# State-space stage: norm moments taken in the prologue, output products a state later, two accumulator banks in the tail

## The edit

- The mean and variance of all 32 row tiles are taken by VectorE in the prologue (first 4 tiles, then 28 after the first convolution), the powers by GpSimd in two calls, the shifts by VectorE. In the loop VectorE's 4 statistics per unit, ScalarE's three small operations and GpSimd's power and shift go.
- `y0` moves from the end of state 1 to the middle of state 2, `y1` to `y3` one state later, VectorE's gating with them; a part of the convolution task `xc1` moves a place earlier, and ScalarE's reading of `xc0` too.
- Of the sums for the second norm (row scale), three small operations of GpSimd become two of VectorE; the power stays with GpSimd.
- In the tail the skip products and the sums of tiles 0 and 2 are issued ahead of the wait for tiles 1 and 3; the last weighted part is added by VectorE, not by a transfer; `o0`, `o1`, `g0`, `g1` alternate between the banks `fy` and `fx`.

```diff
-        EARLY = {2: ["f1"], 3: ["xc0.1"], 4: ["xc0.3"], 5: ["xc1.0"], 6: ["xc1.3"], 7: ["xc2.2"], 8: ["xc3.1"],
+        EARLY = {2: ["f1"], 3: ["xc0.1"], 4: ["xc0.3"], 5: ["xc1.1"], 6: ["xc1.3"], 7: ["xc2.2"], 8: ["xc3.1"],
                  10: ["dt.2", "dt.3"], 11: ["d2", "d3"], 13: ["z0"], 14: ["z3"], 15: ["r"]}
-        LATE = {1: ["y0", "f0"], 2: ["y1", "xc0.0"], 3: ["y2", "xc0.2"], 4: ["y3"], 5: ["xc1.1", "xc1.2"], 6: ["xc2.0", "xc2.1"],
+        LATE = {1: ["f0"], 2: ["xc0.0"], 3: ["y1", "xc0.2"], 4: ["y2", "xc1.0"], 5: ["y3", "xc1.2"], 6: ["xc2.0", "xc2.1"],
                 7: ["xc2.3", "xc3.0"], 8: ["xc3.2", "xc3.3"], 9: ["dt.0", "dt.1"], 10: ["d0", "d1"], 11: ["ct"], 12: ["o1"], 13: ["z1", "z2"],
                 14: ["g0", "g1"]}
-        BETWEEN = {12: ["o0"]}
+        BETWEEN = {2: ["y0"], 12: ["o0"]}
         MID_ACT = {1: ["norms"], 2: ["f1"], 10: ["dt"], 11: ["d2", "d3"], 13: ["z0"], 14: ["x1", "z2", "z3"]}
-        END_ACT = {0: ["moments"], 1: ["f0"], 4: ["xc0"], 5: ["own"], 6: ["xc1"], 7: ["xc2"], 8: ["silus"], 10: ["d0", "d1"],
+        END_ACT = {1: ["f0"], 5: ["own"], 6: ["xc1"], 7: ["xc2"], 8: ["silus"], 10: ["d0", "d1"],
...
-        NEXT_ACT = {3: ["gates"]}
+        NEXT_ACT = {3: ["gates"], 4: ["xc0"]}
...
-            def front_power(F, s):
-                pool.wait_ge(s_pv, lin(F, 1, 1))
-                pool.tensor_tensor(pw[s][:], pv[:], halfneg[:], ALU.pow).then_inc(s_rt, 1)
-                pool.wait_ge(s_rt, lin(F, 1, 1))
-                pool.tensor_tensor(nb[s][:], pw[s][:], neg[:].unsqueeze(2).broadcast_to([P, TJ, 2]), ALU.mult).then_inc(s_pw, 1)
+            def powers(t0, t1, nth):
+
+                pool.wait_ge(s_pv, nth)
+                pool.tensor_tensor(pw[:, :, t0:t1], pv[:, :, t0:t1], halfneg[:, :, t0:t1], ALU.pow).then_inc(s_rt, 1)
...
-            def rms(tile0, nth):
-
-                pool.wait_ge(s_mv2, nth(1))
-                pool.tensor_tensor(ms[:], mv2[:, :, 0], mv2[:, :, 0], ALU.mult).then_inc(s_ms, 1)
-                pool.wait_ge(s_ms, nth(3) + -2)
-                pool.tensor_tensor(ms[:], ms[:], eps_rms[:], ALU.add).then_inc(s_ms, 1)
-                pool.wait_ge(s_ms, nth(3) + -1)
-                pool.tensor_tensor(ms[:], ms[:], mv2[:, :, 1], ALU.add).then_inc(s_ms, 1)
-                pool.wait_ge(s_ms, nth(3))
-                pool.tensor_tensor(R2[:, bass.ds(tile0, TJ)], ms[:], halfneg[:, :, 0], ALU.pow).then_inc(s_rr, 1)
+            def rms_power(tile0, nth):
+
+                pool.wait_ge(s_ms, nth(2))
+                pool.tensor_tensor(R2[:, bass.ds(tile0, TJ)], ms[:], halfneg[:, 0, 0:TJ], ALU.pow).then_inc(s_rr, 1)
...
             F0 = (0, 0, None)
-            front_power(F0, 0)
+            powers(0, TJ, 1)
             for k in range(2):
                 pool.dma_start(acc[1][:, OFF[0]:TJ:2, :], part[:, k], accum_op=ALU.add).then_inc(s_add, 16)
                 pool.wait_ge(s_add, 16 * (k + 1))
             pool.wait_ge(s_xc, 1)
+            powers(TJ, TILES, 2)
...
-                            front_power(F, 1 - hf)
...
-            def moments(F):
-
-                act.wait_ge(s_mv, lin(F, 1, 1))
-                act.activation(neg[:], mv[:, :, 0], ACT.Copy, scale=-1.0)
-                act.activation(pv[:, :, 0], mv[:, :, 1], ACT.Copy, bias=EPS_LN)
-                act.activation(pv[:, :, 1], mv[:, :, 1], ACT.Copy, scale=1.0 + EPS_RMS, bias=EPS_LN * EPS_RMS).then_inc(s_pv, 1)
...
-                            act.wait_ge(s_pw, lin(F, 1, 1))
...
+            def moments(t0, t1):
+
+                for t in range(t0, t1):
+                    last = dve.bn_stats(st[:, t, :], H[:, t, :])
                 link(last, padded=True)
-                for j in range(TJ):
-                    last = dve.bn_aggr(mv[:, j, :], st[:, j, :])
-                last.then_inc(s_mv, 1)
+                for t in range(t0, t1):
+                    last = dve.bn_aggr(mv[:, t, :], st[:, t, :])
+                link(last)
+                dve.tensor_scalar(pv[:, 0, t0:t1], mv[:, t0:t1, 1], EPS_LN, None, ALU.add)
+                dve.tensor_scalar(pv[:, 1, t0:t1], mv[:, t0:t1, 1], 1.0 + EPS_RMS, EPS_LN * EPS_RMS, ALU.mult, ALU.add).then_inc(s_pv, 1)
+
+            def shifts(t0, t1, nth):
+
+                dve.wait_ge(s_rt, nth)
+                for k in range(2):
...
+            def mean_square(nth):
+
+                dve.wait_ge(s_mv2, nth(1))
+                dve.tensor_tensor(ms[:], mv2[:, :, 0], mv2[:, :, 0], ALU.mult).then_inc(s_ms, 1)
+                dve.wait_ge(s_ms, nth(2) + -1)
+                dve.scalar_tensor_tensor(out=ms[:], in0=ms[:], scalar=EPS_RMS, in1=mv2[:, :, 1],
+                                         op0=ALU.add, op1=ALU.add).then_inc(s_ms, 1)
...
+            dve.wait_ge(s_xr, 48)
+            moments(TJ, TILES)
...
+            shifts(TJ, TILES, 2)
...
-                        if n == 0:
-                            stats(i * TJ + (BT if hf == 0 else TJ))
-                        if 2 <= n < 2 + EC:
-                            gated(U, n - 2, 1 - hf)
+                        if 3 <= n < 3 + EC:
+                            gated(U, n - 3, 1 - hf)
...
+                            mean_square(lambda per_: lin(U, per_, per_))
...
+            dve.wait_ge(s_add, added_count(end, 0, 1))
+            dve.wait_ge(s_part, part_count(end, 0, OFF[-1]))
+            off = acc[1][:, OFF[0]:TJ:2, :]
+            dve.tensor_tensor(off, off, part[:, 0], ALU.add).then_inc(s_last, 1)
...
-            for half in range(2):
-                dve.wait_ge(s_full["Y"], y_end + 1 + half)
-                residual(half, fy, t_end).then_inc(s_free["Y"], 1)
-            dve.wait_ge(s_free["Y"], y_end + 2)
+            dve.wait_ge(s_full["Y"], y_end + 1)
+            residual(0, fy, t_end).then_inc(s_free["Y"], 1)
+            dve.wait_ge(s_full["X"], x_end + 1)
+            residual(1, fx, t_end).then_inc(s_free["X"], 1)
...
-            pe.wait_ge(s_acc, lin(end, NS * ND, 2 * ND))
-            pe.wait_ge(s_add, added_count(end, 0))
             pe.wait_ge(s_da, 2 * NB * NS * EC + EC)
             for c in range(EC):
-                output(dA[c], c, 1).then_inc(s_yl, 1)
+                pe.matmul(dA[c][:], diag_d[:, c, :], xc[1][:, c, :], start=True, stop=False)
+            pe.wait_ge(s_acc, lin(end, NS * ND, 2 * ND))
+            for c in range(EC):
+                for j in ON:
+                    pe.matmul(dA[c][:, j * P:(j + 1) * P], acc[1][:, j, c * P:(c + 1) * P], ident[:], start=False, stop=False)
+            pe.wait_ge(s_last, 1)
+            for c in range(EC):
+                for j in OFF:
+                    last = pe.matmul(dA[c][:, j * P:(j + 1) * P], acc[1][:, j, c * P:(c + 1) * P], ident[:],
+                                     start=False, stop=j == OFF[-1])
+                last.then_inc(s_yl, 1)
             pe.wait_ge(s_yg, EC)
-            y_end = len(FSEQ["Y"]) + 2 * NB * len(SEQ["Y"])
-            for q, name in enumerate(("o0", "o1", "g0", "g1", "r")):
-                pe.wait_ge(s_free["Y"], y_end + q)
+            for name, ps, b, before_, done in (("o0", fy, "Y", y_end, 0), ("o1", fx, "X", x_end, 0), ("g0", fy, "Y", y_end, 1),
+                                               ("g1", fx, "X", x_end, 1), ("r", fy, "Y", y_end, 2)):
+                pe.wait_ge(s_free[b], before_ + done)
                 if name == "g0":
                     pe.wait_ge(s_h1, 2 * NB + 1)
-                run(name, None, F0, 1, fy).then_inc(s_full["Y"], 1)
+                if name == "r":
+                    pe.wait_ge(s_free["X"], x_end + 2)
+                run(name, None, F0, 1, ps).then_inc(s_full[b], 1)
 
 
 def routing_phase(nc, io, per, tag, load_weights):
```

More of the change, by code:

```diff
@@ L154, in mamba_phase @@
         diag_d = m.sb("diag_d", [P, EC, P])
-        halfneg = m.sb("halfneg", [P, TJ, 2])
-        mv = m.sb("mv", [P, TJ, 2])
-        st = m.sb("st", [P, TJ, 6])
+        halfneg = m.sb("halfneg", [P, 2, TILES])
+        mv = m.sb("mv", [P, TILES, 2])
+        st = m.sb("st", [P, TILES, 6])
         pad = m.sb("pad", [P, 8])
[L159 to L162, removed]
+        pv = m.sb("pv", [P, 2, TILES])
+        pw = m.sb("pw", [P, 2, TILES])
+        nb = m.sb("nb", [P, 2, TILES])
         st2 = m.sb("st2", [P, TJ, 6])
@@ L165, in mamba_phase @@
         ms = m.sb("ms", [P, TJ])
-        eps_rms = m.sb("eps_rms", [P, TJ])
         x1 = m.sb("x1", [P, TJ, D])
@@ L197, in mamba_phase @@
         s_prep = m.sem("prepared")
-        s_mv = m.sem("moments")
         s_pv = m.sem("variance")
@@ L234, in mamba_phase @@
         s_yl = m.sem("last_y")
+        s_last = m.sem("last_sum")
         s_yg = m.sem("last_y_gated")
@@ L267, in mamba_phase @@
         ND, NO, ADDS = len(ON), len(OFF), NS - 1
+        x_end, y_end = (len(FSEQ[b]) + 2 * NB * len(SEQ[b]) for b in "XY")
         def count(name, U):
@@ L302, in mamba_phase @@
         N_PREP = 1 + EC + 7
-        PER_D = 2 * (2 + 2)
+        PER_D = 2 * 2
         SCANNED, TURNED, KEPT = EC, 8, 2 * NS
@@ L372, in _ @@
```

(77 more changed lines are left out.)

## What the kernel has to compute

```python
def mamba(x, W_in, conv_w, conv_b, W_xproj, W_dt, b_dt, A_log, D_skip, W_out):
    xm, z = jnp.split(x @ W_in.T, 2, axis=-1)
    xc = silu(causal_conv_4_taps(xm, conv_w) + conv_b)
    dt, Bm, Cm = jnp.split(xc @ W_xproj.T, [R, R + N], axis=-1)
    delta = jax.nn.softplus(dt @ W_dt.T + b_dt)
    dA = jnp.exp(delta[..., None] * -jnp.exp(A_log))        # (rows, 512, 16 states)
    dBx = delta[..., None] * Bm[:, :, None, :] * xc[..., None]
    ...                                                     # h = dA_t * h + dBx_t; y_t = sum over states of h * C_t
    y = (y + D_skip * xc) * jax.nn.silu(z)
    return y @ W_out.T
# layer: X = layernorm(x); x1 = X + mamba(rmsnorm(X)); then rmsnorm(x1), router logits, experts
```

## Where the time went without the edit

| | before |
|---|---|
| median of 3 (lowest to highest) | 2373.41 us (2373.22 to 2375.32) |
| profiled execution, its span | 2370.69 us, 2368.8 us |
| TensorE busy, share of the span | 1865.8 us, 79% |
| VectorE | 1642.5 us, 69% |
| ScalarE | 1224.2 us, 52% |
| GpSimd | 1325.7 us, 56% |
| granted TensorE clock, slices 1 to 20 of 40 | 88979797979797979759 |

### One profiled run, no edit

How to read it: one execution, slowest core, us unless ns; L and a number is a source line. 1 busy time by engine, 2 the same in 40 slices (tenths; PEclk the granted TensorE clock), 3 DMA queues, 4 the chain that set the end, 5 groups by cost and what they waited for, 6 DMA issues and landing times. The chain is left out here.

```text
span 2368.8 us, 35255 instructions
## 1 busy us (share of the span) xinstructions
PE 1865.8 (79%) x10204; PEld 1439.8 (61%) x10205; DVE 1642.5 (69%) x3035; ACT 1224.2 (52%) x2096; POOL 1325.7 (56%) x1000
## 2 busy tenths in 40 slices
PE   4887879797979797973999999637876784899970
PEld 1455555554555555552999999625654664799960
DVE  3898989898999898966444444256625997444438
ACT  3787878787878787853233223146613443111112
POOL 2888888888888887851333333246514320455532
PEclk8897979797979797975999999868988996899985
DMA  5344545454545454535111111141000004122225
GB/s 158 79 102 103 111 103 104 104 108 103 113 95 115 96 112 95 116 76 226 45 47 49 49 47 47 63 131 63 1 18 12 18 32 165 58 69 71 71 76 184
DMA packets 110385, 203.18 MB, mean 86 GB/s; under 512 B 12482, under 2 KB 49986, under 8 KB 109459
## 3 DMA queue, kind: packets, MB, share of 16 engines
q0 software_dynamic: 47088, 101.74, 20.2%
q1 hardware_dynamic: 63138, 99.67, 13.2%
HBM read 104.87 MB, written 32.01 MB: 58 GB/s over the span
## 5 line engine op out<-in xcount | busy, mean ns | idle before, releaser
L408 POOL TENSOR_TENSOR a_hs<-a_u,a_b_bc 128x1024 f32<-128x1024 f32 x259 | 644.7, 2713 | 36.8 <-DVE a_delta L766 32.9
L888 DVE TENSOR_TENSOR_SCAN a_hs<-a_dA,a_carry,a_hs 128x512 f32<-128x512 f32 x512 | 627.3, 1265 | 33.0 <-ACT a_dA L615 31.9
L1032 PE MATMUL a_h_ps<-k_ident,a_hs 128*128 128x128 f32 x2064 | 323.7, 301 | 129.1 <-DVE a_acc L818 86.0
L1032 PEld LDWEIGHTS a_h_ps<-k_ident,a_hs 128*128 128x128 f32 x2064 | 261.6, 155 | 257.4 <-issue 70.2
L615 ACT ACTIVATE a_dA<-a_delta,a_a_neg 128x512 f32<-128x512 f32 x512 | 347.3, 685 | 13.0 <-DVE a_hs L888 10.6
L630 ACT ACTIVATE a_part<-a_h_ps,a_c_tok 128x512 f32<-128x512 f32 x242 | 165.0, 682 | 118.0 <-PE a_h_ps L1032 103.7
L418 POOL DMA_DIRECT2D a_acc<-a_part x121 | 157.1, 1298 | 117.2 <-DMA a_acc<-a_part 61.9
L1347 POOL DMA_INDIRECT expert_rows<-m0e_ys,k_pair x71 | 79.1, 1115 | 231.9 <-DVE m0e_ys L1403 217.6
L818 DVE SCALAR_TENSOR_TENSOR a_acc<-a_h_ps,a_c_tok,a_acc 128x512 f32<-128x512 f32 x242 | 176.5, 729 | 43.2 <-PE a_h_ps L1032 41.5
L1366 ACT ACTIVATE m0e_gs<-m0e_g 128x512 f32<-128x512 f32 x71 | 42.4, 597 | 268.3 <-PE m0e_u L1444 268.3
L1413 DVE TENSOR_TENSOR m0e_hT<-m0e_gs,m0e_u 128x512 f32<-128x512 f32 x70 | 48.1, 688 | 188.5 <-ACT m0e_gs L1366 188.5
(11 more groups left out here) (450 smaller groups left out, 3715.4 us busy)
## 6 DMA issues: line engine op xcount, KB each, us to landing
a_acc<-a_part POOLq DMA_DIRECT2D x123, 512.0 KB, 5.6
a_b_bc<-b_rows SPq DMA_DIRECT2D x132, 256.0 KB, 3.4
c_y<-expert_rows SPq DMA_DIRECT2D x16, 512.0 KB, 5.7
q_y<-expert_rows SPq DMA_DIRECT2D x16, 512.0 KB, 5.7
norm_rows<-a_x SPq DMA_DIRECT2D x9, 512.0 KB, 3.3
m0w_up<-in_m_up SPq DMA_DIRECT2D x1, 4096.0 KB, 12.2
m0w_gate<-in_m_gate SPq DMA_DIRECT2D x1, 4096.0 KB, 21.5
m0w_down<-in_m_down SPq DMA_DIRECT2D x1, 4096.0 KB, 30.7
```

Source lines behind the costliest of these rows:

```text
L408: last = pool.tensor_tensor(hs[k][:, w, :], u[s][:, w, :], b_bc[:, k:k + 1, :].broadcast_to([P, width, T]), ALU.mult)
L888: dve.tensor_tensor_scan(hs[k][:, c, :], dA[c][:], hs[k][:, c, :], carry[:, hf, c, n:n + 1], ALU.mult, ALU.add).then_inc(s_scan, 1)
L1032: last = pe.transpose(hT_ps[j % 2][:, c * P:(c + 1) * P], hs[(n - 1) % NBUF][:, c, j * P:(j + 1) * P], ident[:])
```

## On the chip

The kernel now needs 1.8% less time.

The changed kernel took 2331.51 us (median of 4, 2327.51 to 2334.94) against 2373.31 us before (median of 4 in the same comparison): ratio 0.9824, 95% interval 0.9803 to 0.9846, so it is 41.8 us faster. The profiled execution took 2329.12 us, its span is 2327.4 us.

What follows compares the result with a forecast made beforehand. VectorE was taken to lead, GpSimd and TensorE close behind, with the order of waits deciding at a unit's start. Loop 16 plus tail 16 minus prologue 2 made 30 us less: 2344 us, range 2326 to 2362.

Steps and rivals of the forecast that it cites:

- the power: GpSimd's power in the loop, 2.13 us per unit, was predicted to go, off the path.
- loop term: Loop: 2 us saved per unit, 16 us in 8 units, from VectorE's statistics and the moved `y0`.
- What `y0` gives, net: Unit start: VectorE idles 3.08 us behind `y0`; its 4 us move into convolution states, so under 1 us is kept.
- The statistics: Third unit's start: the change takes 1.7 us of statistics out of VectorE's order.
- the two sums: Row-scale sums moved to VectorE in the loop: estimated to put back about 0.4 us.
- The tail: After the loop: four outputs 3.54 us apart to about 1068.5 would end near 1053.7; 15 us saved, perhaps 1 more from two banks.
- The second bank's microsecond: Tail: using two banks saves perhaps 1 us more.
- The prologue: Before the loop: 28 tiles cost VectorE about 13 us while waiting, GpSimd 15 us inside 44.30 us of idleness; 2 us charged.
- The way to the other side: Clock rises a state later, products crowd convolution states: 5 us per unit, 40 in all, about 2384 us; slower by over 0.2%: 0.06.

## Afterwards

### Why the prediction was right in its range, and where its terms were off

The forecast was 2344 us with a range of 2326 to 2362 us, and 0.86 for faster; 2331.5 us lies inside, 12.5 us below the forecast. The direction held, and so did the mechanism of the largest parts: work out of VectorE's order, transposes no longer behind `y0`, a shorter chain in the tail. One step failed, the power. The sum was 16 us for the loop, 16 us for the tail and 2 us charged to the prologue. On the traces the loop got 26.6 us shorter, the tail 13.3 us, the prologue 0.1 us. It was the width of the range that took in a loop term 10.6 us too small.

The main cause of the loop's gain is the place of `y0` at the start of each unit. There TensorE took `y0` ahead of the transposes that VectorE needed next, and `y0` had to wait for a transfer. With that one task put back alone the kernel took 2356.88 us instead of 2331.51 us, the loop was 21.7 us longer, and state 2 took 9.4 us instead of 6.0 us. The norm moments are the second part: with them back in the loop the kernel took 2350.55 us and the loop was 21.8 us longer, 14.1 us of it in state 0, where the statistics stand. The two add up to more than the loop's gain because later states pay for the change: states 3 to 7 got 2.6 us longer per unit and state 14 0.8 us.

- **What `y0` gives, net: the term that was mis-sized.** The prediction read a stall of 3.08 us from the third unit and kept under 1 us of it, because the work moves into the convolution states. The cost there was judged rightly: states 3 to 7 got 2.6 us longer, 0.7 us of it the gating that only changed its state. But the stall was read from one unit, and a mild one: its state 2 took 10.2 us. State 2 stood 2.8 to 7.3 us above a bare state of 6.0 us in the second to eighth units, 5.1 us in the mean, so about 2.5 us were left per unit. Most of this comes from the products: with all four put back early, and the moments out, state 2 was 10.8 us, the loop 13.9 us longer than with the change, and the kernel took 2347.33 us.
- **The statistics: right, the sums dearer.** VectorE was to save 1.7 us and pay 0.4 us for the two sums. State 0 got 2.0 us shorter; with the moments put back it was 7.8 us, 1.7 us more than with the change. State 14 pays 0.8 us for the sums, twice the estimate; with the sums put back on GpSimd state 14 got that back, states 2 and 3 got 0.9 us longer, and the kernel took 2333.20 us, no measurable difference.
- **The power, called off the path: this step failed.** It stood in GpSimd's order behind the issue of a transfer that had to wait for the one before it, and ScalarE's decay factors waited for the shift behind it, 18.2 us in the loop before. As long as the products stood early this was nearly hidden: with them early and the moments gone, state 2 took 10.8 us against 11.1 us before. With `y0` moved it was not hidden: with the moments put back into the changed kernel ScalarE waited 9.1 us for the shift in five units, and states 2 and 3 together were 1.2 us longer in the mean, 8.6 us over the loop. No run put the power back without the statistics.
- **How the two parts add up.** With the moments left in the loop, the other parts shortened the loop by only 4.8 us (969.3 to 964.5); with the products left early, by 12.7 us (969.3 to 956.6); together by 26.6 us, where the two add up to 17.5. This does not show that the two waits hid each other in equal parts. In state 2 moving the products alone brought 11.1 us down to 6.9 us, and moving the moments alone only to 10.8 us. And the 17.5 us pay twice for the row-scale sums, which these two kernels and the changed one all have on VectorE: state 14 is 5.6, 7.3 and 6.6 us longer in them over the eight units than before, so about 6 of the missing 9.1 us stand there.
- **The tail: the mechanism held, the size was 16 us for 13.3.** The four outputs were counted at 3.54 us each, from the first two; the trace of before has skip products of 2.05 and 1.91 us, then two of 1.02 us, so the last gating ended at 1065.2 and not near 1068.5. The end of the new tail was forecast well by two misses that nearly cancel, which is luck: 17.6 us after the start of the last scan pair, where 17.2 us were measured, but VectorE's sum started 2.7 us sooner than assumed, and from its start to the last gating it took 6.5 us and not 4.3 us. With the old tail put back, the stretch from the last scan pair to the next phase's first gather was 12.2 us longer. The second bank's microsecond is there: from the start of `o0` to the start of the copies behind the second residual it is 8.02 us after and 8.98 us before.
- **The prologue: charged 2 us, cost nothing.** The statistics of 28 tiles took VectorE 11.5 us (39.53 to 51.05), where 13 us were assumed. 56 columns of power took 9.31 us, 0.17 us each, where 8 columns in the loop took 2.13 us, 0.27 us each; the larger call has the smaller price per column, and ended 6.03 us before GpSimd was needed.
- **The way to the other side**, a clock that rises a state later and convolution states that get 5 us longer, did not come. In the third unit the granted clock rose 16.4 us after the first scan, against 20.5 us before, and `y0` moved into a stretch at the higher level (2.4 GHz rather than 1.2 GHz), where its two skip matmuls took 1.15 us instead of 2.07 us, so a part of its work shrank by moving.

That work behind a waiting instruction waits as well shows on two engines of the kernel before: GpSimd's power began at 202.09, right behind the transfer issued at 201.32, though its inputs had been written by 195.6, and TensorE's transposes began at 210.52, behind `y0` at 206.17. The Trainium skill, page "PSUM — Partial Sum Buffer", section "Engine vs sequencer instructions", says that the queues of ScalarE, VectorE and GpSimd are strictly first in, first out, and that TensorE's matmuls start in program order; the trace agrees.

What stays open is how much of `y0`'s cost was the transfer's landing and how much its own work at the lower clock. With `y0` alone put back, its waits for the landing add up to 13.2 us in the eight units, while state 2 was 3.4 us longer per unit, 27 us in all; so the landing can be at most about half of it. No run took one away without the other. Nor did a run leave `y1` to `y3` in their old states with `y0` in its new place, so it is not shown that they had to move.

### What to carry to other kernels

A task that waits for a transfer belongs behind the work that the leading engine needs next, even if the engine that does it has time where it stands: ahead of the transposes `y0` made state 2 3.4 us longer, and in the middle of state 2 it left the state at a bare 6.0 us. Where a stall repeats, size it from all its occurrences, not from one, and look for a second engine that waits behind the same event: its wait may show only when the first one is gone. When two parts are put back one at a time, compare state by state before calling the rest an effect of the one on the other; a cost that both runs carry is counted twice. What can be made once before a loop and hidden there, as the moments were, is to be priced in the state where it stood in the way, not by its share of busy time.

### What the runs showed of the hardware

The transfer that adds `part` was often the event that others waited for, and its time from issue to landing went with what was issued beside it. In the kernel before, second unit, it was issued at 192.06, right behind the store of the normed rows at 191.71, and took 8.7 us; after the change it was issued at 190.73, ahead of the store at 192.47, and took 5.1 us. With the sums back on GpSimd it came behind the store again (189.65 after 188.40) and took 7.7 us. To be first was not enough: at the start of the fifth and the seventh unit of the changed kernel it was issued 0.7 us ahead of the store and took 8.6 and 9.2 us. That the store caused it was not tried by itself.

The granted clock of TensorE in the tail: before, after 9.25 us without work, it was 0.50 of full speed until 1060.3 us, where the first two outputs started (2.05 and 1.91 us per pair of skip matmuls), and 1.00 behind that, where the other two ran (1.02 us). In the new tail the skip products began 0.5 us after the last transposes had begun, the clock was 1.00 from 1017 us on, and all eight of their matmuls took 3.60 us, 0.45 us each.
